# Row maxima of some tiles from a + relu(b - a), with the differences made by TensorE

## The chip, the cores and the metric

The kernel runs on one core of one Trainium2 chip. The metric is the device time of the whole program in microseconds (us), the median of several runs. The profile is one execution recorded by the hardware profiler.

## What is computed

One transformer layer on x of 4 x 2048 tokens and 256 features. The tokens are normalised, and two branches read the result: attention with 16 heads of 16 features, and a gated feed-forward of 768. Both are added to x.

```python
xn = _layernorm(x, axis=-1)
x = x + attn(xn, w_qkv, w_out) + ffn(xn, w_gate, w_up, w_down)

# in attn: q, k, v of shape (B, L, H, Dh) = (4, 2048, 16, 16), q and k rotated
scores = jnp.einsum('blhd,bmhd->bhlm', q, k) * scale
attn = jax.nn.softmax(scores, axis=-1)
out = jnp.einsum('bhlm,bmhd->blhd', attn, v).reshape(B, L, D)
```

With 4 sequences and 16 heads there are 64 score matrices of 2048 x 2048. The softmax needs the maximum of each of their rows, or a value near it, before the exponentials.

## The kernel before, in words

Each engine has its own program, and counting semaphores order them. **Stage A** (some 482 us) walks over 16 blocks of 512 tokens: layer norm, the projections to q, k and v, the rotation, the feed-forward branch. It leaves q and k as pairs of 16-bit parts in DRAM, v in SBUF, and the feed-forward result in DRAM.

**Stage B** is attention, and the change lies there alone. Its work is cut into steps, one for each tile of 128 query rows: 16 tiles a head (TILES), 64 heads (HEADS), so 1024 steps with maxima (N1), plus some at the end in which the pipeline runs empty. The function `step(c)` of each engine's program is written out for every c, and holds three layers of work, for three different tiles:

- **Maxima of tile c.** `max_half(c, half)` on TensorE (L664 to L683) forms the scores of 128 query rows against 1024 keys: two matmuls of 512 columns, one from partitions 0 to 47 (r = 0) and one from partitions 64 to 111 (r = HALF), so that they lie in different rows of the array. They fill banks 0 and 1 (half 0) or 2 and 3 (half 1) and raise `s1_full`. VectorE takes the maximum over the 1024 values with one reduction (L1289) and raises `s1_used`; `max_half` of half n waits until the reduction of half n - 2 is done. So one step has 2 reductions, a head 32 of them.
- **Scores again, transposed, for tile c - 19** (FIRST2 = TILES + LAG = 19): four matmuls of 512 columns (L739), alternately on the two groups of rows, each into the next bank of a ring of three (banks 4, 5, 6; `take_bank`, L689, waits on `s2_used` until ScalarE has done the item three before). ScalarE takes each with one exponential into `probs` (L893), in order of the ring.
- **probs times v for tile c - 21**, on TensorE (L714): per half of a step 4 matmuls of 256 columns in float32, each recorded as two, on four groups of columns, so 8 records a half. They sum into bank 7 over a head's 16 tiles.

The order on TensorE within a step is: maxima half 0; scores 0 and 1; probs times v, first part; maxima half 1; scores 2 and 3; probs times v, second part. TensorE, VectorE and ScalarE each run their own steps in that fixed order.

Once a head: when its 32 reductions are done, GpSimd (`split_max`, L1009 to L1032) turns the maxima into three 16-bit parts; TensorE transposes them in step 16h + 17 (L729), as one more item of the ring, which ScalarE copies (L880); SyncE writes them by DMA beside q (L438), and the second scores of that head, from step 16h + 19 on, need them. In step 16h + 36 ScalarE copies bank 7 out (L872); the sums are inverted in step 16h + 42 by VectorE (L1285), spread by DMA, and GpSimd divides (L1046). GpSimd's loop is, for each head h: `copy_v(h)`, `split_max(h)`, `divide(h - 1)`. Its last step before that loop is clearing `inv_rows` (L1008), once the last store of stage A has landed.

In the first head (steps 0 to 15, and on to 18) there is nothing but maxima: the second scores begin in step 19, probs times v in step 21.

Of the kernel before, what the change touches and what calls it, by code (L numbers as in the profile page):

```python
# [21 lines left out]
F16 = mybir.dt.float16  # L22
# [6 lines left out]
P = 128  # L29
# [17 lines left out]
LAG = 3  # L47
RING = 3
Y_BUFS = 8

PV_LAG = 2
PROBS = PV_LAG + 1
# [20 lines left out]
def layer_program(nc, x, w_qkv, w_out, w_gate, w_up, w_down, cos_tab, sin_tab, ident_in, out, y_dram, qk_dram, inv_dram):  # L73
# [17 lines left out]
    def sb(stack, name, shape, dt=F32):  # L91
        return stack.enter_context(nc.sbuf_tensor(name, shape, dt))

    def sem(name):
        return keep.enter_context(nc.semaphore(name))
# [100 lines left out]
    probs = sb(sB, "probs", [P, PROBS, TILES * P])  # L196

    acc_sb = sb(sB, "acc_sb", [P, 2, BANK])
    sums = sb(sB, "sums", [P, TILES])
    inv_sum = sb(sB, "inv_sum", [P, TILES])  # L200
    inv_rows = sb(sB, "inv_rows", [P, BANK])
# [72 lines left out]
    acc_saved = sem("acc_saved")  # L274
    v_ready = sem("v_ready")
    stab_step = sem("stab_step")
    sums_moved = sem("sums_moved")
    sum_inv = sem("sum_inv")
    inv_stored = sem("inv_stored")
# [34 lines left out]
        return n  # L314


    def stab_items(c):

        return 1 if head_of(c, STAB_AT) is not None else 0
# [4 lines left out]

    ring_items = [0]
    for c in range(STEPS_B):
        ring_items.append(ring_items[c] + score_items(c) + stab_items(c))

    def items_before(c):

        return ring_items[c]

    def run_steps(step):

# [159 lines left out]
    def _(pe):  # L494
# [172 lines left out]
        def max_half(c, half):  # L667

            hl, t = divmod(c, TILES)
            if t == 0 and half == 0:  # L670
                pe.wait_ge(qk_loaded[hl % SLOTS], 16 * QK_LOADS * (hl // SLOTS + 1))
            n = 2 * c + half
            if n >= 2:
                pe.wait_ge(s1_used, n - 1)
            s = hl % SLOTS
            for j in range(2):
                cols = (2 * half + j) * BANK
                r = HALF * j
                mm = pe.matmul(bank(2 * half + j), q_op[r:r + ROWS, s, t * P:(t + 1) * P], k_op[r:r + ROWS, s, cols:cols + BANK],  # L679
                               start=True, stop=True)  # L680
            mm.then_inc(s1_full, 1)

        def step(c):  # L683
# [12 lines left out]
            def weigh_v(part):  # L696

                g3 = g2 - PV_LAG
                if 0 <= g3 < N1:
                    h, t = divmod(g3, TILES)  # L700
                    if t == 0 and part == 0:
                        pe.wait_ge(v_ready, h + 1)
                        if h >= 1:
                            pe.wait_ge(acc_saved, h)
                    if part == 0:
                        pe.wait_ge(s2_used, items_before(c - PV_LAG + 1))

                    n0, n1 = part * (BANK // 2), (part + 1) * (BANK // 2)
                    if t == TILES - 1:
                        if part == 1:  # L710
                            return
                        n1 = BANK
                    for j in range(4):
                        mm = pe.matmul(bank(7)[32 * j:32 * j + 32, n0:n1], v_op[:, h % 2, t, :],  # L714
                                       probs[:, g3 % PROBS, j * BANK + n0:j * BANK + n1],
                                       start=(t == 0 and part == 0), stop=(t == TILES - 1), tile_position=(0, 32 * j))
                    if n1 == BANK:
                        mm.then_inc(pv_done, 1)

            for j in range(4):  # L720
                if j == 2:
# [32 lines left out]
    def _(act):  # L754
# [103 lines left out]
        def step(c):  # L858
# [15 lines left out]
            def take_stab(item):  # L874

                h = head_of(c, STAB_AT)
                if h >= 1:
                    act.wait_ge(stab_loaded, 32 * h)
                b = arrived(item)
                nc.scalar.activation(stabT[:, :], bank(b).bitcast(F16)[0:STAB_PARTS * TILES, 0:P], ACT.Copy).then_inc(s2_used, 1)  # L880

            g2 = c - FIRST2
            if PROBS <= g2 < N1:
# [17 lines left out]
    def _(pool):  # L901
# [139 lines left out]
        def divide(h):  # L1041
# [3 lines left out]
            pool.wait_ge(inv_spread, 64 * (h + 1))  # L1045
            nc.gpsimd.tensor_tensor(acc_sb[:, u, :], acc_sb[:, u, :], inv_rows[:, :], ALU.mult).then_inc(o_ready, 1)  # L1046

        for h in range(HEADS):
            copy_v(h)
            split_max(h, h == 0)  # L1050
            if h >= 1:
                divide(h - 1)
# [3 lines left out]
    def _(dve):  # L1056
# [218 lines left out]
        def step(c):  # L1275
            hl, t = divmod(c, TILES)

            if t == 0 and 2 <= hl < HEADS:
                dve.wait_ge(stab_step, STAB_STEPS * (hl - 2) + 2)
            h = head_of(c, INV_AT)  # L1280
            if h is not None:
                dve.wait_ge(sums_moved, 64 * (h + 1))
                if h >= 1:
                    dve.wait_ge(inv_stored, 16 * (h))
                nc.vector.reciprocal(inv_sum[:, :], sums[:, :]).then_inc(sum_inv, 1)  # L1285
            if c < N1:
                for half in range(2):
                    dve.wait_ge(s1_full, 2 * c + half + 1)
                    nc.vector.tensor_reduce(row_max[:, hl % 2, t, half:half + 1], psum[:, 2 * half * BANK:(2 * half + 2) * BANK],  # L1289
                                            AX.X, ALU.max).then_inc(s1_used, 1)  # L1290

            if c > N1 and (c - N1) % 2 == 0:
                add_y((c - N1) // 2 - 1)
# [48 lines left out]
```

## Time and profile before

| | us |
|---|---|
| three runs | 2955.6, 2955.85, 2956.34 (median 2955.85) |
| profiled execution, its own time | 2953.22 |
| profiled execution, span | 2951.4 |
| busy in the span: TensorE, VectorE, ScalarE, GpSimd | 2860.2, 2683.4, 2463.5, 522.7 |
| stage B, first matmul to the end of the span | 482.6 to 2951.4 |

The profiled execution is 2.63 us (0.09%) under the median of the runs. Times in the rows count from the start of the span. PE is TensorE's matmuls, PEld its weight loads, DVE VectorE, ACT ScalarE, POOL GpSimd, SPq the DMA issues of SyncE. A row of a timeline gives the start, the length from the first start to the last end, and how many instructions it merges.

### The profile page before, as it was taken

What the parts mean: (1) busy time and instruction counts of PE and PEld (TensorE: products, weight loads), DVE (VectorE), ACT (ScalarE), POOL (GpSimd) and SP (SyncE); (2) the same over time, 40 slices, a digit from 0 to 9 for tenths busy, and PEclk for the clock granted to TensorE, in tenths of its full rate; (3) what the DMA queues carried; (4) which work ended last, traced back from release to release, by engine and by line L of the source; (5) the groups of instructions that cost most, each with busy time, mean ns of one, the idle gap of its engine ahead of it and who ended that gap; (6) DMA issues with size and microseconds to landing.
All of it is one profiled execution on the core that took longest, in us unless ns stands there. A gap on an engine that the chain in (4) does not pass through costs nothing.

```text
span 2951.4 us, 67323 instructions
## 1 busy us (share of the span) xinstructions
PE 2860.2 (97%) x27416; PEld 1057.3 (36%) x27416; DVE 2683.4 (91%) x2910; ACT 2463.5 (83%) x4609; POOL 522.7 (18%) x1087
## 2 busy tenths in 40 slices
PE   5999997999999999999999999999999999999999
PEld 4566663233333333333333333333333333333336
DVE  6676667999999999999999999999999999999952
ACT  4545542899999999999999999999999999999972
POOL 4666662000000000000000000000000000000000
PEclk8999997899999999999999999999999999999999
DMA  3233231111111111111111111111111111111125
GB/s 108 82 105 113 91 106 51 26 32 31 31 31 30 31 31 32 31 32 31 31 31 31 31 31 31 31 31 31 31 31 31 31 31 31 31 31 31 31 63 179
DMA packets 124601, 137.14 MB, mean 46 GB/s; under 512 B 43264, under 2 KB 103296, under 8 KB 124288
## 3 DMA queue, kind: packets, MB, share of 16 engines
q1 hardware_dynamic: 124288, 132.79, 16.5%
q8 instruction: 218, 3.57, 0.5%
q14 instruction: 95, 0.78, 0.1%
HBM read 88.15 MB, written 34.08 MB: 41 GB/s over the span
## 4 chain that ended last, share of the span: by engine, by line
PE 87%; ACT 5%; DVE 5%; issue 2%; DMA 1%; SPq 0%; POOL 0%; DVEq 0%; ACTq 0%; POOLq 0%
PE psum L714 37%; PE psum L679 20%; PE psum L739 17%; PE psum L589 5%; PE psum L561 4%; ACT probs L893 3%; PE psum L662 2%; DVE row_max L1289 2%; ACT acc_sb L872 1%; PE psum L604 1%; ACT hT L796 1%; DVE stats L1061 1%; DVE xnT L1085 1%; DVE h L1213 0%; ACT silu L809 0%
## 5 line engine op out<-in xcount | busy, mean ns | idle before, releaser
L1289 DVE TENSOR_REDUCE row_max<-psum 128x1 f32<-128x1024 f32 x2048 | 2332.2, 1213 | 24.0 <-PE psum L679 23.0
L893 ACT ACTIVATE probs<-psum 128x512 f32<-128x512 f32 x4096 | 2179.2, 595 | 162.3 <-PE psum L739 59.6
L714 PE MATMUL psum<-probs,v_op 128*32 128x256 f32 x15872 | 1296.6, 398 | 0.0
L739 PE MATMUL psum<-q_op,k_op 51*128 51x512 f16 x4096 | 854.0, 381 | 19.1 <-ACT probs L893 15.6
L679 PE MATMUL psum<-k_op,q_op 48*128 48x512 f16 x4096 | 807.6, 391 | 21.3 <-DVE row_max L1289 19.8
L679 PEld LDWEIGHTS psum<-k_op,q_op 48*128 48x128 f16 x4096 | 196.6, 93 | 874.9 <-DVE row_max L1289 570.1
L714 PEld LDWEIGHTS psum<-probs,v_op 128*32 128x32 f32 x15872 | 312.4, 108 | 523.4 <-issue 484.8
L739 PEld LDWEIGHTS psum<-q_op,k_op 51*128 51x128 f16 x4096 | 365.1, 94 | 256.8 <-ACT probs L893 66.9
L1046 POOL TENSOR_TENSOR acc_sb<-acc_sb,inv_rows 128x512 f32<-128x512 f32 x64 | 81.7, 1276 | 1686.9 <-DMA inv_rows<-inv_dram 1686.9
L589 PE MATMUL psum<-xnT,wf 128*128 128x512 f16 x768 | 178.8, 379 | 0.0
L803 ACT ACTIVATE parts<-qk_rot 128x512 f16<-128x512 f32 x64 | 40.1, 627 | 147.6 <-POOL qk_rot L969 147.6
L1213 DVE SCALAR_TENSOR_TENSOR h<-psum,h_fix,silu 128x512 f32<-128x512 f32 x96 | 71.9, 749 | 95.7 <-ACT silu L809 95.4
L561 PE MATMUL psum<-wq,xnT 128*128 128x512 f16 (+1 forms) x768 | 129.9, 330 | 9.8 <-DVE y_blk L1222 8.5
L1016 POOL TENSOR_TENSOR ahead<-row_max 128x16 f32<-128x16 f32 x64 | 13.8, 215 | 490.6 <-DVE row_max L1289 490.6
L809 ACT ACTIVATE silu<-psum,gate_fix 128x512 f32<-128x512 f32 x96 | 66.5, 692 | 40.8 <-PE psum L589 40.8
L981 POOL TENSOR_TENSOR hT<-h,hT 128x512 f16<-128x512 f32 x80 | 93.2, 1174 | 38.5 <-ACT hT L796 38.5
L589 PEld LDWEIGHTS psum<-xnT,wf 128*128 128x128 f16 x768 | 72.4, 98 | 72.3 <-issue 0.2
L561 PEld LDWEIGHTS psum<-wq,xnT 128*128 128x128 f16 x768 | 74.7, 99 | 64.6 <-issue 14.4
L1272 DVE TENSOR_TENSOR y_in<-psum,y_in 128x512 f32<-128x512 f32 x32 | 22.1, 692 | 82.6 <-PE psum L662 82.6
L612 PE MATMUL psum<-wdT,hT 128*128 128x256 f16 x768 | 86.4, 272 | 9.2 <-POOL hT L981 9.2
L969 POOL TENSOR_TENSOR qk_rot<-rot_c,rot_s 128x512 f32<-128x512 f32 x64 | 81.2, 1270 | 31.3 <-DVE rot_s L1200 26.7
L612 PEld LDWEIGHTS psum<-wdT,hT 128*128 128x128 f16 x768 | 74.1, 98 | 21.1 <-ACT hT L796 12.8
(103 smaller groups left out, 1025.1 us busy)
## 6 DMA issues: line engine op xcount, KB each, us to landing
qk_dram<-staged SPq DMA_DIRECT2D x64, 256.0 KB, 4.8
q_op<-qk_dram SPq DMA_DIRECT2D x128, 128.0 KB
k_op<-qk_dram SPq DMA_DIRECT2D x128, 128.0 KB
x_ln<-in_x SPq DMA_DIRECT2D x16, 512.0 KB, 4.3
x_res<-in_x SPq DMA_DIRECT2D x16, 512.0 KB, 5.1
y_dram<-y_blk SPq DMA_DIRECT2D x16, 512.0 KB, 3.3
k_op<-qk_dram SPq DMA_DIRECT2D x128, 64.0 KB
q_op<-qk_dram SPq DMA_DIRECT2D x128, 64.0 KB
```

The costliest lines, as they stand in the source:

```text
L561: mm = pe.matmul(dst, xnT[:, xp, c, t * P:(t + 1) * P], wqkvT[:, wp, c, e0:e1], start=(c == 0 and n == 0), stop=(c == KT - 1 and n == 2))
L589: mm = pe.matmul(bank(dst), w[:, wp, c, j * P:(j + 1) * P], xnT[:, xp, c, :], start=(c == 0 and n == 0), stop=(c == KT - 1 and n == len(ff ...
L612: mm = pe.matmul(bank(DOWN_BANK[t], D), hT[:, hp, j, t * P:(t + 1) * P], wdT[:, wp, j, :], start=(j == 0 and n == 0), stop=(j == HT - 1 an ...
L679: mm = pe.matmul(bank(2 * half + j), q_op[r:r + ROWS, s, t * P:(t + 1) * P], k_op[r:r + ROWS, s, cols:cols + BANK], start=True, stop=True)
L714: mm = pe.matmul(bank(7)[32 * j:32 * j + 32, n0:n1], v_op[:, h % 2, t, :], probs[:, g3 % PROBS, j * BANK + n0:j * BANK + n1], start=(t == ...
L739: pe.matmul(bank(b), k_op[r:e, h % SLOTS, t * P:(t + 1) * P], q_op[r:e, h % SLOTS, j * BANK:(j + 1) * BANK], start=True, stop=True).then_i ...
L893: nc.scalar.activation(probs[:, g2 % PROBS, j * BANK:(j + 1) * BANK], bank(b), ACT.Exp, scale=to_score).then_inc(s2_used, 1)
L969: nc.gpsimd.tensor_tensor(qk_rot[:, t % 2, :], rot_c[:, t % 2, :], rot_s[:, t % 2, :], ALU.add).then_inc(qk_ready, 1)
L981: nc.gpsimd.tensor_tensor(hT[:, 1, j, :], h32[:, j % H_BUFS, :], hT[:, 0, j, :], ALU.subtract).then_inc(hlo_ready, 1)
L1046: nc.gpsimd.tensor_tensor(acc_sb[:, u, :], acc_sb[:, u, :], inv_rows[:, :], ALU.mult).then_inc(o_ready, 1)
L1213: nc.vector.scalar_tensor_tensor(h32[:, j % H_BUFS, :], bank(PAIR_BANK[BLK + j] + 1), h_fix[:, j:j + 1], silu[:, j % 2, :], ALU.mult, ALU. ...
L1289: nc.vector.tensor_reduce(row_max[:, hl % 2, t, half:half + 1], psum[:, 2 * half * BANK:(2 * half + 2) * BANK], AX.X, ALU.max).then_inc(s1 ...
```

## The change

In 26 + 63 of the 2048 halves, the second matmul of `max_half` (b, keys 512 to 1023 of the half) is left out. These are both halves of tiles 3 to 15 of the first head (26), and half 1 of tile 8 of each other head (63). In their place TensorE forms b - a in a bank of the ring, one step ahead, as two matmuls that accumulate: q times b's keys, and q times the negated keys of a (`k_neg`), both from partitions 64 to 111. ScalarE turns that into relu(b - a) in `over` (two buffers), and VectorE adds a (512 values in PSUM) and `over`, taking the maximum of the sums, which is the row maximum over a and b. GpSimd makes `k_neg` for each head: for the first from both halves (1024 values a partition), for the others from half 1 (512 values).

```diff
+DIFF_FROM = 3
+DIFF_TILES = (8,)
...
+    diffs = [(c, half) for c in range(DIFF_FROM, TILES) for half in range(2)]
+    diffs += [(TILES * h + t, 1) for h in range(1, HEADS) for t in DIFF_TILES]
...
-        ring_items.append(ring_items[c] + score_items(c) + stab_items(c))
+        ring_items.append(ring_items[c] + len(diff_halves(c)) + score_items(c) + stab_items(c))
...
-            for j in range(2):
+            for j in range(1 if (c, half) in diff_number else 2):
...
+            for half in diff_halves(c):
+                h, t = divmod(c + 1, TILES)
+                pe.wait_ge(neg_ready, h + 1)
+                b = take_bank(item)
+                q_tile = q_op[HALF:HALF + ROWS, h % SLOTS, t * P:(t + 1) * P]
+                n0 = (2 * half + 1) * BANK
+                pe.matmul(bank(b), q_tile, k_op[HALF:HALF + ROWS, h % SLOTS, n0:n0 + BANK], start=True, stop=False)
+                pe.matmul(bank(b), q_tile, k_neg[HALF:HALF + ROWS, h % 2, half, :], start=False, stop=True).then_inc(s2_full, 1)
+                item += 1
...
+            for half in diff_halves(c):
+                d = diff_number[c + 1, half]
+                if d >= 2:
+                    before_at, before_half = diffs[d - 2]
+                    act.wait_ge(s1_used, 2 * before_at + before_half + 1)
+                b = arrived(item)
+                nc.scalar.activation(over[:, d % 2, :], bank(b), ACT.Relu).then_inc(s2_used, 1)
+                item += 1
...
+        def negate(h):
+            pool.wait_ge(qk_loaded[h % SLOTS], 16 * QK_LOADS * (h // SLOTS + 1))
+            if h >= 2:
+                pool.wait_ge(s1_full, 2 * TILES * (h - 1))
+            first = 0 if h == 0 else 1
+            halves = k_op[:, h % SLOTS, :].rearrange("p (a b n) -> p a b n", a=2, b=2)
+            nc.gpsimd.tensor_scalar(k_neg[:, h % 2, first:2, :], halves[:, first:2, 0, :], -1.0, None, ALU.mult).then_inc(neg_ready, 1)
+
+        pool.wait_ge(rows_cleared, 1)
+        negate(0)
         for h in range(HEADS):
             copy_v(h)
+            if h + 1 < HEADS:
+                negate(h + 1)
             split_max(h, h == 0)
...
+                    d = diff_number.get((c, half))
+                    if d is not None:
+                        dve.wait_ge(s2_used, diff_item(c, half) + 1)
+                        nc.vector.tensor_tensor_reduce(over[:, d % 2, :], bank(2 * half), over[:, d % 2, :], 1.0, LOWEST,
+                                                       ALU.add, ALU.max, row_max[:, hl % 2, t, half:half + 1]).then_inc(s1_used, 1)
+                        continue
```

In order, the parts are: the list of the halves, the numbering of the ring's items (the difference comes first in its step), `max_half`, TensorE's step (behind `max_half(c, 0)` and ahead of the scores), ScalarE's step (ahead of the exponentials), GpSimd, and VectorE's step. `k_neg` and `over` are new buffers of stage B alone.

## Rows read from the trace of the kernel before

**Rows 1.** The page: busy share in 40 equal slices.
```profile
PE   5999997999999999999999999999999999999999
...
DVE  6676667999999999999999999999999999999952
ACT  4545542899999999999999999999999999999972
```

**Rows 2.** Groups of instructions, stretch 540 to 2840 us: line, engine, shapes, count | busy us, mean ns | idle before.
```profile
L1289 DVE TENSOR_REDUCE row_max<-psum 128x1 f32<-128x1024 f32 x1998 | 2275.3, 1213 | 21.2 <-PE psum L679 20.3
L893 ACT ACTIVATE probs<-psum 128x512 f32<-128x512 f32 x3996 | 2127.2, 595 | 135.8 <-PE psum L739 33.5
L714 PE MATMUL psum<-probs,v_op 128*32 128x256 f32 (+1 forms) x15480 | 1262.9, 398 | 0.0
L739 PE MATMUL psum<-q_op,k_op 51*128 51x512 f16 x3996 | 826.8, 380 | 15.7 <-ACT probs L893 15.6
L679 PE MATMUL psum<-k_op,q_op 48*128 48x512 f16 x3996 | 778.1, 386 | 0.0
```

**Rows 3.** Timeline, a step in the middle of a head and the start of the next.
```profile
1655.52 0.39 PE L679 MATMUL psum<-k_op,q_op 48*128 48x512 f16 x2
1655.53 0.23 PEld L739 LDWEIGHTS psum<-q_op,k_op 51*128 51x128 f16 x2
...
1655.75 0.38 PE L739 MATMUL psum<-q_op,k_op 51*128 51x512 f16 x2
...
1656.06 0.64 PE L714 MATMUL psum<-probs,v_op 128*32 128x256 f32 x8
...
1656.63 0.39 PE L679 MATMUL psum<-k_op,q_op 48*128 48x512 f16 x2
...
1656.86 0.41 PE L739 MATMUL psum<-q_op,k_op 51*128 51x512 f16 x2
...
1657.20 0.64 PE L714 MATMUL psum<-probs,v_op 128*32 128x256 f32 x8
...
1657.77 0.39 PE L679 MATMUL psum<-k_op,q_op 48*128 48x512 f16 x2
```

**Rows 4.** Timeline, VectorE alone, a head and the start of the next.
```profile
1636.94 12.53 DVE L1289 TENSOR_REDUCE row_max<-psum 128x1 f32<-128x1024 f32 x11 [0.31 <-PE psum L679]
1649.39 0.24 DVE L1285 RECIPROCAL inv_sum<-sums 128x16 f32<-128x16 f32 x1
1649.55 23.88 DVE L1289 TENSOR_REDUCE row_max<-psum 128x1 f32<-128x1024 f32 x21
1673.74 12.53 DVE L1289 TENSOR_REDUCE row_max<-psum 128x1 f32<-128x1024 f32 x11 [0.31 <-PE psum L679]
```

**Rows 5.** Timeline, second half of the step with the transpose of the maxima.
```profile
1665.62 0.39 PE L679 MATMUL psum<-k_op,q_op 48*128 48x512 f16 x2
...
1666.10 0.64 PE L739 MATMUL psum<-q_op,k_op 51*128 51x512 f16 x2
1666.27 0.27 ACT L880 ACTIVATE stabT<-psum 48x128 f16<-48x128 f16 x1
1666.35 0.09 PEld L739 LDWEIGHTS psum<-q_op,k_op 51*128 51x128 f16 x1 [0.16 <-ACT probs L893]
1666.53 1.08 ACT L893 ACTIVATE probs<-psum 128x512 f32<-128x512 f32 x2
...
1667.24 0.39 PE L679 MATMUL psum<-k_op,q_op 48*128 48x512 f16 x2
```

**Rows 6.** Timeline, start of stage B: TensorE and GpSimd.
```profile
486.62 0.52 POOL L1008 MEMSET inv_rows<- 128x512 f32 x1 [9.93 <-DMA y_dram<-y_blk]
...
487.09 0.40 POOL L1039 COPY v_op<-v_space 128x256 f32<-128x256 f32 x1
...
487.77 0.61 PE L679 MATMUL psum<-k_op,q_op 48*128 48x512 f16 x2 [0.52 <-DVE row_max L1289]
```

**Rows 7.** Granted clock by stage: us, busy of PE, PEld, DVE, ACT, POOL (count), PEclk, DMA share, GB/s.
```profile
483.50:519.30 35.80, 18.85 (x62) 3.26 (x62) 35.80 (x32) 0.00 (x0) 0.87 (x2) 0.50 0.02 7
519.30:526.10 6.80, 3.87 (x13) 0.73 (x13) 6.80 (x8) 1.55 (x2) 2.17 (x9) 0.50 0.03 5
526.10:534.70 8.60, 8.60 (x42) 1.96 (x42) 7.23 (x8) 6.20 (x12) 0.00 (x0) 0.50 0.36 71
...
540.00:2840.00 2300.00, 2284.25 (x23534) 712.98 (x23531) 2278.83 (x2060) 2164.36 (x4120) 213.03 (x620) 1.00 0.13 31
```

**Rows 8.** Timeline, the maxima and scores of the lower clock.
```profile
526.11 0.61 PE L739 MATMUL psum<-q_op,k_op 51*128 51x512 f16 x2 [0.40 <-DMA q_op<-stabT]
526.51 0.63 PE L679 MATMUL psum<-k_op,q_op 48*128 48x512 f16 x2
```

**Rows 9.** Groups by shape, whole span: nearest durations for the new instructions.
```profile
L1272 DVE TENSOR_TENSOR y_in<-psum,y_in 128x512 f32<-128x512 f32 x32 | 22.1, 692 | 82.6 <-PE psum L662 82.6
L1154 DVE TENSOR_REDUCE down_max<-v_space 128x1 f32<-128x1536 f32 x1 | 1.8, 1752 | 0.0
L943 POOL CAST v_space<-v_space 128x1536 f32<-128x1536 int32 x1 | 1.5, 1462 | 2.9 <-DMA v_space<-in_w_down 2.9
L981 POOL TENSOR_TENSOR hT<-h,hT 128x512 f16<-128x512 f32 x80 | 93.2, 1174 | 38.5 <-ACT hT L796 38.5
L893 ACT ACT_TABLE_LOAD x1 | 1.3, 1283 | 0.0
```

**Rows 10.** Who waited for whom, stretch 540 to 2840 us: us in total, times, longest.
```profile
PEld psum L679 <- DVE row_max L1289: 531.7, 1291, 0.4
...
POOL ahead L1016 <- DVE row_max L1289: 452.3, 62, 35.4
```

More of the change, by code:

```diff
@@ L49 @@
 Y_BUFS = 8
+LOWEST = -3.0e38
+DIFF_FROM = 3
+DIFF_TILES = (8,)
 PV_LAG = 2
@@ L198, in layer_program @@
     acc_sb = sb(sB, "acc_sb", [P, 2, BANK])
+    k_neg = sb(sB, "k_neg", [P, 2, 2, BANK], F16)
+    over = sb(sB, "over", [P, 2, BANK])
     sums = sb(sB, "sums", [P, TILES])
@@ L276, in layer_program @@
     stab_step = sem("stab_step")
+    neg_ready = sem("neg_ready")
     sums_moved = sem("sums_moved")
@@ L314, in sequence_of, with diff_halves @@
         return n
+    diffs = [(c, half) for c in range(DIFF_FROM, TILES) for half in range(2)]
+    diffs += [(TILES * h + t, 1) for h in range(1, HEADS) for t in DIFF_TILES]
+    diff_number = {at: d for d, at in enumerate(diffs)}
+    def diff_halves(c):
+        return [half for half in range(2) if (c + 1, half) in diff_number]
     def stab_items(c):
@@ L326, in layer_program, with diff_item @@
     for c in range(STEPS_B):
-        ring_items.append(ring_items[c] + score_items(c) + stab_items(c))
+        ring_items.append(ring_items[c] + len(diff_halves(c)) + score_items(c) + stab_items(c))
     def items_before(c):
         return ring_items[c]
+    def diff_item(c, half):
+        return ring_items[c - 1] + diff_halves(c - 1).index(half)
     def run_steps(step):
```

## The prediction

> **What bounds the kernel now.** The page's slices [rows 1] show three engines at 90% or more from about 520 us to 2800 us, so busy shares don't name the bound. The change takes work from VectorE and gives it to TensorE and ScalarE; all hangs on which of them paces stage B.
>
> The groups of the steady stretch [rows 2] tell more. Ahead of the matmuls of the maxima (L679), the only ones that wait for VectorE's reductions, TensorE sat idle for 0.0 us in 2300; ahead of the scores (L739) for 15.7 us, for ScalarE; VectorE sat 20.3 us waiting for TensorE. The list of waits seems to say the opposite, 531.7 us of weight loads waiting for a reduction [rows 10]. But a weight load runs beside the matmuls ahead of it, so its idle time is no time of TensorE's; the matmul groups decide.
>
> The timeline of a step [rows 3] says why. TensorE's starts are 1655.52 (maxima), 1655.75 (scores, 0.23 later), 1656.06 (probs times v, 0.31 later), 1656.63 (0.57 later), then the same again to 1657.77: a step is **2.25 us**, with no hole. VectorE needs 2.26: 21 reductions in 23.88 us, one of them 1.21 long, make (23.88 - 1.21) / 20 = 1.13 us each, two a step [rows 2, 4]. It looks slower, yet over a head it is not: in the 1673.74 - 1636.94 = 36.80 us of a head it did 32 reductions and a reciprocal, 32 x 1.13 + 0.24 = 36.4, and stood 0.31 us for TensorE [rows 4], which loses time in a few steps of each head (below). **TensorE paces a head, VectorE follows some 0.3 to 0.4 us behind.** A VectorE with less to do shortens nothing there.
>
> The first head is different. From 483.5 to 519.3 VectorE is busy all of 35.80 us, TensorE 18.85 at the lower clock (0.50, so 1.2 GHz), ScalarE not at all [rows 7]. There VectorE is the bound.
>
> **Part 1: 63 halves in the steady heads, tile 8, half 1.** Taken from TensorE: the second matmul of a pair. Two matmuls on different rows of the array start together and take the time of one, as the pair in [rows 3] does (2 in 0.39 us, the next work 0.23 after), so this saves 0. Taken from VectorE: about 1.13 - 0.61 = 0.5 us (below), worth 0, as shown.
>
> Added to TensorE, in step 16h + 7: two matmuls of 512 columns, both on partitions 64 to 111, so one after the other. The nearest row is the step from maxima to scores, 0.23 us [rows 3]. Count from the maxima's start as 0: first difference matmul at 0.23, second at 0.45, score 0 beside it (other rows), score 1 at 0.68. Before, score 1 started at 0.23. So **+0.45 us**.
>
> Added to ScalarE: a relu of 512 values. An exponential lasts 0.60 and the next starts 0.49 after it (two in 1.08) [rows 5]; I take the same. The second difference matmul ends at 0.45 + 0.38 = 0.83; relu from 0.87, the exponentials of scores 0 and 1 from 1.37 and 1.86. TensorE, 0.45 late, has maxima half 1 at 1.56 and wants scores 2 and 3 at 1.79. But the ring holds three, and score 3 needs the bank of score 0, whose exponential ends at 1.37 + 0.60, so score 3 starts at about 2.01: **+0.23 us** of waiting. The step with the transposed maxima is the only one today with a fifth item, and shows it: the weight load of its score 3 waits 0.16 us for ScalarE, and from maxima to maxima that half takes 1667.24 - 1665.62 = 1.62 us where a half takes 1.11 to 1.14 [rows 3, 5], +0.49 for an item whose ScalarE part lasts only 0.27. In the next step ScalarE has caught up (its four exponentials take 1.98 of 2.25).
>
> Together 0.45 + 0.23 = **0.68 us a head, 63 x 0.68 = 42.8 us**. Behind TensorE's late step stands VectorE, which has slack; nothing is due by DMA then.
>
> The bounds of this term. Below: no wait on the ring, 0.45, so 28.4 us. Above: both weight loads stand bare, as ahead of probs times v (0.31 in place of 0.23), with 0.05 more for the new wait on `neg_ready`: 0.68 + 2 x 0.08 + 0.05 = 0.89, 56 us.
>
> How many weight loads are bare also has a rule. The row first: score 1's weights go into the rows of the array that the running maxima matmul uses, both weight loads begin in 1655.53 to 1655.76, while it runs, and the scores start on time [rows 3]. The Trainium skill, "TensorE: Matmul & The Clock Gate", section "Part 3: Packing small matmuls — row/col tiling", says that a weight load overlaps a running matmul only where the row groups differ; the trace doesn't agree. It is a rival below.
>
> **Part 2: 26 halves in the first head.** VectorE's add with maximum has two operands of 512. A reduction of 1536 lasts 1.75, of 1024 1.21 [rows 2, 9], so 512 elements cost 0.54, and a reduction of 512 would last 0.68; the add of PSUM and SBUF lasts 0.69 [rows 9]. Taken: 0.69 long, 0.61 from start to start. It can't be under 0.6 by this slope; were two operands to cost twice, it is 1.13, as now.
>
> Three things can pace a step here. VectorE: 2 x 0.61 = 1.2. Relu and add share two buffers, so the relu for tile c + 1 waits for the add of tile c: 0.60 + 0.69, with 0.1 for two hand-overs, make 1.4 us a step, whatever the clock. TensorE: four difference matmuls in a row on the same rows (the maxima's single ones run beside them), 4 x 0.23 = 0.9 at the full clock, and 4 x 0.40 to 0.43 = 1.7 at the lower one, where maxima follow scores by 0.40 [rows 8]. Today the clock rose 8.6 us after TensorE had become gap-free [rows 7]; here it is gap-free from step 2 on. I take four steps at 1.7 and nine at 1.4: 19.4 us in place of 13 x 2.26 = 29.4, **-10.0 us**.
>
> Against it stands a late start. `negate(0)` waits until `inv_rows` is cleared, from 486.62, next start 487.09 [rows 6]. It handles 1024 values a partition: by the cast, 1462 ns for 1536, 1.0 us; by the subtraction, 1174 for 512, 2.3 [rows 9]; I take 1.3, nearer the cast, which has one operand too. TensorE in step 2 stands at the difference for tile 3 until 488.4, and behind that wait is `max_half(2, 1)`, which ran at 487.77. It now goes beside the fourth difference matmul, 488.45 + 3 x 0.43 = 489.7, and is done 0.61 later; VectorE then begins at 490.3 where it began at 488.7: **+1.6 us** (+1.3 to +2.6).
>
> So part 2 is **-8.4 us**. Bounds: no loss at the start and the full clock at once, 13 x (1.4 - 2.26) = -11; VectorE's add as slow as today, +2.
>
> **Part 3: what else moves.** GpSimd's other 63 `negate` calls, 0.5 to 1.2 us each, stand ahead of `split_max`; cover: GpSimd waits there 452.3 / 62 = 7.3 us a head for VectorE's last reduction [rows 10]. Without that cover each would put the second scores of a head back by its length. Copying v and the DMA queues see nothing. Steps 16 to 18 keep 2.26 each; their light load [rows 7] will probably bring the lower clock back for step 19, as today, so 0 (-2 to +2).
>
> **Sum.** 42.8 - 8.4 = **+34.4 us**. Against the profiled execution: 2953.22 + 34.4 = 2987.6; the median stands 2.63 over that, so **2990.2 us**.
>
> **Rivals.**
> - *VectorE paces the steady heads.* For it: its 2.26 a step against TensorE's 2.25, and the 531.7 us of weight loads. Then a half saves 0.5 us as long as it isn't TensorE's turn: -63 x 0.48 - 8.4 = -39, **2917 us**, faster. It decides once TensorE's idle time ahead of L679 is over 0.5 us a head; the row has 0.0 [rows 2]. Chance 0.04.
> - *The two matmuls slip into TensorE's schedule for nothing,* the ring doesn't wait, and only part 2 counts: **2947 us**. The 0.08 by which probs times v starts later behind the scores than scores behind maxima is all the room that I see. 0.04.
> - *Part 1 costs a third of what I say,* cancelling part 2: about **2956**. 0.04.
> - *Bare weight loads* on same rows, 0.31 from start to start in place of 0.23: 2 x 0.08 x 63 = 10 more, **3000 us**. 0.12. It is what the page's rule makes of it.
> - *ScalarE changes its table* from exponential to relu and back: 2 x 1.28 us [rows 9] x 63 = 161 more, **3151 us**. Against it: ScalarE copies too (L880) between exponentials [rows 5], with only that one load for L893 in the trace. 0.02. The Trainium skill, "ScalarE: Activation LUTs", section "Table sets: the hidden batching unit", puts relu into every set; no row shows relu.
> - The forecast: 0.74.
>
> **Numbers.** A measurement of this kernel can tell 0.2%, 5.9 us, from no change. Faster: 0.04 + 0.04 = 0.08. Same: 0.04. Slower: 0.88. The range takes the bounds of the forecast: low 28.4 - 11 = +17, rounded down to 2970 us; high, 56 - 8 = +48, and bare loads, 3005 us. Left out are both faster cases, no change, the tables, and a little of the forecast: under 0.2.
>
> **What would show it.** Right: steps 16h + 7 of 2.9 us and all others of 2.25; the groups of L679 still without idle time; VectorE's idle time up by about 1.2 us a head, for TensorE; weight loads of score 3 in that step waiting for ScalarE; in the first head steps near 1.4 and the clock at 1.00 by about 495 us, VectorE through with it near 511 where it was about 519.3. Wrong: a head shorter than 36.8 us, or idle time of TensorE for VectorE anywhere after 540 us, or a first head as long as now.

## The result and the profile after

The changed kernel takes 2992.1 us (median of 4 runs, 2991.48 to 2993.57) where the kernel before takes 2955.72 (4 runs): **ratio 1.0124, 95% interval 1.0108 to 1.014**, slower. The forecast was 2990.2. The profiled execution took 2991.48 us of its own, 38.3 more than that of before; its span is 2989.7.

The same groups as in [rows 2], in the stretch from 540 to 2870 us of the changed kernel. Columns: line, engine, shapes, count | busy us, mean ns | idle before.

```profile
L1351 DVE TENSOR_REDUCE row_max<-psum 128x1 f32<-128x1024 f32 x1925 | 2210.1, 1214 | 79.3 <-PE psum L702 78.9
L935 ACT ACTIVATE probs<-psum 128x512 f32<-128x512 f32 x3973 | 2111.1, 596 | 131.2 <-PE psum L772 43.4
...
L772 PE MATMUL psum<-q_op,k_op 51*128 51x512 f16 x3972 | 862.1, 380 | 15.8 <-ACT probs L935 15.6
L702 PE MATMUL psum<-k_op,q_op 48*128 48x512 f16 x3910 | 774.0, 386 | 0.0
```

The maxima (now L702) still have 0.0 us of idle time ahead of them: the row shows no wait of TensorE for VectorE. VectorE's idle time for TensorE rose from 20.3 to 78.9 us. It has less to do, and stands idle more.

The cost sits in one step a head. This is step 16h + 7 of one head, TensorE and ScalarE, from its maxima to those of the next step, with the two exponentials before it (timeline of the changed kernel: start us, length us, engine, line). Compare [rows 3].

```profile
1694.64 1.08 ACT L935 ACTIVATE probs<-psum 128x512 f32<-128x512 f32 x2
...
1695.13 0.39 PE L702 MATMUL psum<-k_op,q_op 48*128 48x512 f16 x2
...
1695.36 0.38 PE L772 MATMUL psum<-q_op,k_op 51*128 51x512 f16 x1
1695.36 0.38 PE L749 MATMUL psum<-k_op,q_op 48*128 48x512 f16 x1
1695.37 0.09 PEld L750 LDWEIGHTS psum<-k_neg,q_op 48*128 48x128 f16 x1
1695.58 0.38 PE L750 MATMUL psum<-k_neg,q_op 48*128 48x512 f16 x1
1695.77 0.09 PEld L772 LDWEIGHTS psum<-q_op,k_op 51*128 51x128 f16 x1 [0.32 <-ACT probs L935]
1695.80 0.38 PE L772 MATMUL psum<-q_op,k_op 51*128 51x512 f16 x1
1696.06 0.60 ACT L921 ACTIVATE over<-psum 128x512 f32<-128x512 f32 x1 [0.33 <-PE psum L750]
...
1696.10 0.64 PE L737 MATMUL psum<-probs,v_op 128*32 128x256 f32 x8
1696.55 2.06 ACT L935 ACTIVATE probs<-psum 128x512 f32<-128x512 f32 x4
...
1696.67 0.39 PE L702 MATMUL psum<-k_op,q_op 48*128 48x512 f16 x2
...
1696.90 0.68 PE L772 MATMUL psum<-q_op,k_op 51*128 51x512 f16 x2
1697.11 1.23 DVE L1351 TENSOR_REDUCE row_max<-psum 128x1 f32<-128x1024 f32 x1 [0.20 <-PE psum L702]
1697.19 0.09 PEld L772 LDWEIGHTS psum<-q_op,k_op 51*128 51x128 f16 x1 [0.40 <-ACT probs L935]
1697.51 0.64 PE L737 MATMUL psum<-probs,v_op 128*32 128x256 f32 x8
...
1698.09 0.39 PE L702 MATMUL psum<-k_op,q_op 48*128 48x512 f16 x2
```

The step lasts 1698.09 - 1695.13 = 2.96 us in place of 2.25. Its first half takes 1.54 in place of 1.11, and two things meet in it. The two difference matmuls follow each other by 0.22 us (1695.36, 1695.58), which puts score 1 at 1695.80. And score 1's weight load waits until 1695.77 for an exponential (0.32 <-ACT): the ring. With one item more in it, score 1 needs the bank of score 3 of the step before, whose exponential ends at 1695.72; without the item it needed that of score 2, which is done half a microsecond earlier. In the second half the last score should start with its partner at 1696.90; its weight load waits until 1697.19 for an exponential (0.40 <-ACT): the ring again. VectorE, at 1697.11, waits for TensorE.

The first head. Timeline of its start, TensorE, GpSimd and VectorE; compare [rows 6].

```profile
485.65 0.52 POOL L1050 MEMSET inv_rows<- 128x512 f32 x1 [8.60 <-DMA y_dram<-y_blk]
486.27 2.79 POOL L1097 TENSOR_SCALAR k_neg<-k_op 128x1024 f16<-128x1024 f16 x1
```

```profile
489.11 0.61 PE L749 MATMUL psum<-k_op,q_op 48*128 48x512 f16 x1 [1.34 <-POOL k_neg L1097]
```

```profile
491.46 1.23 DVE L1351 TENSOR_REDUCE row_max<-psum 128x1 f32<-128x1024 f32 x1 [2.10 <-PE psum L702]
492.60 0.68 DVE L1348 CUSTOM_DVE_ANT_0 over<-psum,over 128x512 f32<-128x512 f32 x1
493.21 0.08 DVE L1348 DVE_READ_ACCUMULATOR2_ANT row_max<- 128x1 f32 x1
```

The negation of 1024 values a partition takes 2.79 us, TensorE waits for it, and VectorE stands for 2.10 us. Its add with maximum is recorded as two instructions, 0.68 and 0.08 us. And the granted clock by stage, to be laid beside [rows 7]:

```profile
489.10:513.90 24.80, 24.20 (x80) 7.89 (x81) 17.89 (x52) 15.52 (x26) 1.76 (x2) 0.50 0.00 1
513.90:520.40 6.50, 3.92 (x15) 0.78 (x15) 6.48 (x8) 1.55 (x2) 2.16 (x9) 0.50 0.01 3
520.40:529.10 8.70, 8.32 (x40) 1.87 (x40) 8.00 (x7) 6.02 (x12) 0.00 (x0) 0.50 0.26 65
529.10:540.00 10.90, 10.90 (x115) 3.43 (x112) 9.56 (x10) 9.62 (x20) 1.50 (x1) 1.00 0.06 23
```

TensorE is busy 24.20 of 24.80 us, and the clock stays at 0.50 (1.2 GHz) through all of it.

### The profile page after: what moved, and what is told of

It reads as the page before. It is cut to its first block, busy times and chain, and to the rows that moved or that the text cites. A ratio compares the mean times of both kernels' runs of the same rounds, so it can differ in the third digit from the quotient of the medians.

```text
span 2989.7 us, 68070 instructions
## 1 busy us (share of the span) xinstructions
PE 2910.4 (97%) x27505; PEld 1072.4 (36%) x27505; DVE 2655.9 (89%) x2999; ACT 2505.7 (84%) x4698; POOL 617.1 (21%) x1151
## 3 DMA queue, kind: packets, MB, share of 16 engines
q8 instruction: 219, 3.59, 0.5%
## 4 chain that ended last, share of the span: by engine, by line
PE 88%; ACT 5%; DVE 3%; issue 2%; DMA 1%; POOL 0%; SPq 0%; DVEq 0%; ACTq 0%; POOLq 0%
PE psum L737 36%; PE psum L702 21%; PE psum L772 18%; PE psum L611 5%; PE psum L583 4%; ACT probs L935 3%; PE psum L684 2%; ACT acc_sb L905 1%; PE psum L626 1%; PE psum L750 1%; ACT hT L829 1%; DVE stats L1116 1%; DVE xnT L1140 1%; DVE h L1268 0%; ACT silu L842 0%
## 5 line engine op out<-in xcount | busy, mean ns | idle before, releaser
L1351 DVE TENSOR_REDUCE row_max<-psum 128x1 f32<-128x1024 f32 x1959 | 2249.3, 1214 | 85.0 <-PE psum L702 84.6
L772 PE MATMUL psum<-q_op,k_op 51*128 51x512 f16 x4096 | 894.8, 381 | 18.4 <-ACT probs L935 15.6
L702 PE MATMUL psum<-k_op,q_op 48*128 48x512 f16 x4007 | 808.3, 390 | 7.0 <-DVE row_max L1351 4.6
L702 PEld LDWEIGHTS psum<-k_op,q_op 48*128 48x128 f16 x4007 | 196.8, 93 | 854.3 <-issue 464.7
L1023 POOL TENSOR_TENSOR hT<-h,hT 128x512 f16<-128x512 f32 x80 | 93.3, 1175 | 38.3 <-ACT hT L829 38.3
L1097 POOL TENSOR_SCALAR k_neg<-k_op 128x512 f16<-128x512 f16 (+1 forms) x64 | 97.1, 1517 | 17.2 <-DMA k_op<-qk_dram 17.1
L921 ACT ACTIVATE over<-psum 128x512 f32<-128x512 f32 x89 | 53.1, 597 | 42.0 <-PE psum L750 34.2
```

What stands on the lines that cost most here:

```text
L772: pe.matmul(bank(b), k_op[r:e, h % SLOTS, t * P:(t + 1) * P], q_op[r:e, h % SLOTS, j * BANK:(j + 1) * BANK], start=True, stop=True).then_i ...
L1023: nc.gpsimd.tensor_tensor(hT[:, 1, j, :], h32[:, j % H_BUFS, :], hT[:, 0, j, :], ALU.subtract).then_inc(hlo_ready, 1)
L1097: nc.gpsimd.tensor_scalar(k_neg[:, h % 2, first:2, :], halves[:, first:2, 0, :], -1.0, None, ALU.mult).then_inc(neg_ready, 1)
```

## The experiments

In what follows a step's length is the time from its first maxima matmul to that of the next, from the trace's records; the table gives the median over the same step of the heads 4 to 62, the mean length of these heads, and the sums for the beginning. Each row is one execution.

```
us                           16h+7  16h+11  mean head   steps 0-16  16-19  19-32
before                       2.247  2.247   36.86       35.80       6.70   31.62
after                        2.951  2.247   37.55       30.79       6.45   31.92
e1 first head only           2.247  2.247   36.87       32.27       6.46   32.61
e2 later heads only          2.951  2.247   37.57       35.80       6.70   31.96
e3 longer VectorE            2.247  2.256   37.00       35.80       6.70   32.27
e4 difference as an extra    2.951  2.247   37.56       35.80       6.70   32.80
e5 short relu                2.649  2.247   37.27       35.80       6.70   32.04
e6 one matmul                2.735  2.247   37.35       35.81       6.70   32.82
e7 two tiles                 2.951  2.950   38.27       35.80       6.70   33.15
e8 both groups of rows       2.247  2.247   36.86       29.99       6.45   31.75
e9 early negation            2.247  2.247   36.86       27.13       6.45   32.58
e10 from tile 1              2.247  2.247   36.87       25.77       6.45   32.39
e11 filled, 128 rows         2.247  2.247   36.86       36.35       6.70   33.08
e12 filled, 48 rows          2.247  2.247   36.85       39.35       7.29   32.22
```

**The two parts apart.** The first head alone:

```diff
-DIFF_TILES = (8,)
+DIFF_TILES = ()
...
-            if h + 1 < HEADS:
+            if h + 1 < HEADS and DIFF_TILES:
```

> Only the 26 halves of the first head are changed; the 63 later ones and their negations on GpSimd are as before the change. Theory (VectorE paces the first head, TensorE the others): the first head gains the 5 us that the changed kernel's steps 0 to 16 showed (30.8 in place of 35.8 us), all else stays, so about 2951 us, ratio 0.998. Rival (the first head's gain is given back before step 32, since the later stages wait for the same DMA and the same rise of the clock): 2955 to 2956, ratio 1.000.

Measured: 2949.07 us against 2954.23, ratio 0.9984 (0.9975 to 0.9993). The theory holds. Steps 0 to 16 take 32.27 us in this execution, 1.5 more than in that of the changed kernel, since GpSimd got its turn later: its memset started at 487.13 in place of 485.65, when the last store of stage A had landed, so the negated keys came at 490.5, and VectorE stood 3.59 us and not 2.10:

```profile
487.13 0.52 POOL L1050 MEMSET inv_rows<- 128x512 f32 x1 [9.94 <-DMA y_dram<-y_blk]
```

```profile
492.93 1.22 DVE L1351 TENSOR_REDUCE row_max<-psum 128x1 f32<-128x1024 f32 x1 [3.59 <-PE psum L702]
```

The later heads alone:

```diff
-DIFF_FROM = 3
+DIFF_FROM = 16
```

> Only the 63 halves of the later heads are changed. Theory: every step 16h + 7 takes 2.95 us and all others 2.25, so 63 x 0.70 = 44 us more, about 3000 us, ratio 1.015. Rival (part of the loss comes from the first head or its clock): under 2992.

Measured: 2998.48 us, ratio 1.0153 (1.0137 to 1.0168), +44.3 us. As the theory has it: 63 x 0.704 = 44.4 us.

**Is VectorE's time worth anything?** More of it, in the kernel before:

```diff
+    spare = sb(keep, "spare", [P, 64])
...
+                    if hl >= 1 and t == 8 and half == 1:
+                        nc.vector.tensor_reduce(spare[:, hl:hl + 1], psum[:, 2 * BANK:2 * BANK + 192], AX.X, ALU.max)
                     nc.vector.tensor_reduce(row_max[:, hl % 2, t, half:half + 1], psum[:, 2 * half * BANK:(2 * half + 2) * BANK],
```

> The kernel before, with one more reduction of 192 values on VectorE in step 16h + 8 of each later head, whose result nobody reads: 0.2 x 1.05 + 0.06, about 0.26 us of VectorE. Theory (VectorE has 0.3 to 0.4 us of room in each head): 0 to +2 us, ratio 1.000. Rival (VectorE paces the steady heads): 63 x 0.26 = +16 us, ratio 1.0055.

Measured: 2962.4 us, ratio 1.0029 (1.0018 to 1.004), +8.2 us. Neither theory's number. Groups of this run, 540 to 2840 us:

```profile
L1292 DVE TENSOR_REDUCE row_max<-psum 128x1 f32<-128x1024 f32 x1990 | 2265.2, 1211 | 19.3 <-PE psum L680 18.9
L1291 DVE TENSOR_REDUCE spare<-psum 128x1 f32<-128x192 f32 x63 | 21.8, 346 | 0.0
```

```profile
L680 PE MATMUL psum<-k_op,q_op 48*128 48x512 f16 x3980 | 775.1, 386 | 2.1
```

The added reduction lasts 0.346 us, 0.26 from start to start (0.08 of it overlaps, as with the long ones). The mean head grows by 0.14. So VectorE's room was 0.26 - 0.14 = **0.12 us a head**, not the 0.31 that it stands idle: the steps after 16h + 10 grow to VectorE's 2.262, since TensorE at 2.247 has caught up with it until it must wait. VectorE's idle time of 18.9 us is as before, in the one place of the head where TensorE loses time. Room and idle time are two things. And of the 8.2 us that TensorE now loses to VectorE, the idle time ahead of its maxima (L680) shows 2.1. Waits of some hundredths of a microsecond hardly appear there, probably because matmul records overlap (in [rows 3] the maxima last 0.39 and the next work starts after 0.23).

Less of it is the other side. The difference is made, and its gain is not taken:

```diff
-            for j in range(1 if (c, half) in diff_number else 2):
+            for j in range(2):
...
-                    if d is not None:
+                    if False:
```

> As the run with the later heads alone, but TensorE keeps the second matmul of the pair and VectorE reduces all 1024 values as before: the difference and the relu are made and not read, so VectorE saves nothing. Theory (the pair costs no more than one matmul, VectorE's half microsecond is worth nothing): the same time as the run of the later heads alone, within 1 us, about 3000 us. Rival (VectorE's saving is worth something and the second matmul of the pair costs something): 63 x 0.5 = 32 us more for the one, 63 x 0.23 = 14 us more for the other.

Measured: 2997.3 us, ratio 1.0148 (1.0132 to 1.0164); the run of the later heads alone has 2998.48. Step 16h + 7 is 2.951 in both. **VectorE's saved half microsecond a head is worth nothing** beside the added items, nor does leaving out the pair's second matmul gain anything. No run makes VectorE's work shorter and nothing else; that this would gain nothing in the kernel before rests on the step, which stays at TensorE's 2.247 us though VectorE needs 2.262, and on the 0.0 us ahead of L679.

**What the 0.70 us is made of.** Both runs start from the one just shown. The relu on 32 of 512 columns:

```diff
-                nc.scalar.activation(over[:, d % 2, :], bank(b), ACT.Relu).then_inc(s2_used, 1)
+                nc.scalar.activation(over[:, d % 2, 0:32], bank(b, 32), ACT.Relu).then_inc(s2_used, 1)
```

> As the run with the difference as an extra (2997.3 us, steps 16h + 7 of 2.95), but the relu takes 32 of the 512 columns, so that ScalarE's part is short (186 + 32 x 0.83 ns by the slope, about 0.2 us in place of 0.6); the two matmuls stay. Theory (0.45 of the 0.70 us is TensorE's two matmuls, 0.23 the wait of score 3 for ScalarE through the ring of three): the wait shrinks with ScalarE's part, steps 16h + 7 of 2.70 to 2.75 us, total about 2983. Rival (all 0.70 us lies on TensorE, for instance in bare weight loads): 2.95 and 2997 as before.

Measured: 2977.8 us, ratio 1.0083 (1.0067 to 1.0098). The relu lasts 0.197 us there:

```profile
L921 ACT ACTIVATE over<-psum 128x32 f32<-128x32 f32 x63 | 12.4, 197 | 21.2 <-PE psum L750 20.6 <-PE psum L772 0.6
```

Step 16h + 7 takes 2.649 us, even less than expected. Its first half, from maxima to maxima, keeps the 1.54 us that it has with the long relu (1.11 in the kernel before); the second falls from 1.41 to 1.11 (1.14 before). So 0.30 of the 0.70 us is the wait of score 3, which the relu's length makes.

One matmul in place of two:

```diff
-                pe.matmul(bank(b), q_tile, k_op[HALF:HALF + ROWS, h % SLOTS, n0:n0 + BANK], start=True, stop=False)
-                pe.matmul(bank(b), q_tile, k_neg[HALF:HALF + ROWS, h % 2, half, :], start=False, stop=True).then_inc(s2_full, 1)
+                pe.matmul(bank(b), q_tile, k_op[HALF:HALF + ROWS, h % SLOTS, n0:n0 + BANK], start=True, stop=True).then_inc(s2_full, 1)
```

> As the run with the difference as an extra, but with one matmul in place of two (no negated keys), and the relu of all 512 columns. Theory: one matmul costs 0.23 us, the wait on the ring stays as long as the relu, so steps 16h + 7 of 2.72 us, total about 2983. Rival (a second matmul on the same rows costs a bare weight load too, 0.31 or more): steps of 2.64 or less, total 2978 or less. Rival (ScalarE alone sets the step): 2.95 as before.

Measured: 2984.4 us, ratio 1.0104 (1.0088 to 1.0119); the step takes 2.735, 0.216 us less. That is the theory's number, but not for its reason. The step of one head (timeline of this run, in which L749 is the one matmul, L771 the scores and L920 the relu):

```profile
1658.23 0.39 PE L702 MATMUL psum<-k_op,q_op 48*128 48x512 f16 x2
...
1658.46 0.38 PE L749 MATMUL psum<-k_op,q_op 48*128 48x512 f16 x1
1658.87 0.09 PEld L771 LDWEIGHTS psum<-q_op,k_op 51*128 51x128 f16 x1 [0.40 <-ACT probs L934]
1658.87 0.39 PE L771 MATMUL psum<-q_op,k_op 51*128 51x512 f16 x1
1658.93 0.60 ACT L920 ACTIVATE over<-psum 128x512 f32<-128x512 f32 x1
...
1659.76 0.39 PE L702 MATMUL psum<-k_op,q_op 48*128 48x512 f16 x2
...
1660.07 0.09 PEld L771 LDWEIGHTS psum<-q_op,k_op 51*128 51x128 f16 x1 [0.20 <-ACT probs L934]
...
1660.96 0.39 PE L702 MATMUL psum<-k_op,q_op 48*128 48x512 f16 x2
```

The first half takes 1.53 us, as good as the 1.54 with two matmuls. TensorE could have begun score 1 at 1658.68, 0.22 after the one matmul; its weight load waits until 1658.87 for an exponential of the step before. The gain lies in the second half, 1.20 in place of 1.41: the relu begins 0.22 us earlier after the step's start (0.71 in place of 0.92), so score 3 gets its bank that much earlier. **So the ring sets all of the 0.49 us by which this step is too long,** 0.42 at score 1 and 0.07 at score 3; TensorE's one matmul would have let score 1 start earlier. With two matmuls the first half's excess, 0.43 us, has two causes of the same length, the ring and TensorE's row of matmuls; the ring alone would make it, and whether the matmuls alone would, no run shows.

**Twice the dose:**

```diff
-DIFF_FROM = 3
-DIFF_TILES = (8,)
+DIFF_FROM = 16
+DIFF_TILES = (8, 12)
```

> Only the later heads, with tiles 8 and 12 of each changed in place of tile 8. Theory (each such half adds 0.70 us to TensorE, VectorE has ever more room): steps 16h + 7 and 16h + 11 of 2.95, 88 us over the kernel before, about 3043. Rival (part of the first one's cost is paid once a head, or the second one's saving on VectorE counts): under 3030.

Measured: 3041.44 us, ratio 1.0297 (1.0282 to 1.0313), +87.1 us; both steps take 2.95. The cost is one for each half that is changed.

**The first head, spread over both groups of rows** (the edit starts from the run with the first head alone):

```diff
-                r = HALF * j
+                r = HALF * (half if (c, half) in diff_number else j)
...
-                q_tile = q_op[HALF:HALF + ROWS, h % SLOTS, t * P:(t + 1) * P]
+                r = HALF * (1 - half)
+                q_tile = q_op[r:r + ROWS, h % SLOTS, t * P:(t + 1) * P]
```

(and `k_op` and `k_neg` from row r on).

> Only the first head, as in the first run of this study (2949.1 us), but the work is spread over both groups of array rows: half 0 has its difference on partitions 64 to 111 and its single maxima matmul on 0 to 47, half 1 the other way round, so that a step is three matmuls long on each in place of four. Theory (four matmuls in a row at the lower clock make the 1.71 us steps): 3 x 0.43 = 1.28 at the lower clock, then the chain of relu and add paces at 1.4, steps 3 to 14 save 0.3 us each, about 3.6 us, to 2945.5; if the clock rises with more of the array at work, the same 1.4. Rival (the relu's chain or VectorE paces already): 1.71 and 2949 as before.

Measured: 2946.49 us against 2954.39, ratio 0.9975 (0.9964 to 0.9985). The steps alternate between 1.52 and 1.64 us where they took 1.71: shorter, so four matmuls in a row were the pace, but not 1.4. VectorE's timeline has the rest:

```profile
495.35 0.69 DVE L1349 CUSTOM_DVE_ANT_0 over<-psum,over 128x512 f32<-128x512 f32 x1 [0.38 <-PE psum L702]
495.96 0.08 DVE L1349 DVE_READ_ACCUMULATOR2_ANT row_max<- 128x1 f32 x1
495.96 0.69 DVE L1349 CUSTOM_DVE_ANT_0 over<-psum,over 128x512 f32<-128x512 f32 x1
496.58 0.08 DVE L1349 DVE_READ_ACCUMULATOR2_ANT row_max<- 128x1 f32 x1
496.82 0.69 DVE L1349 CUSTOM_DVE_ANT_0 over<-psum,over 128x512 f32<-128x512 f32 x1 [0.16 <-PE psum L702]
```

It waits for single maxima matmuls (0.16 to 0.38 us), which at the lower clock last 0.60 and start only when VectorE has freed their bank. The clock stayed at 0.50. The intervals of this run and of the first head alone overlap; the step lengths tell the two apart, the totals don't.

**The late start.** GpSimd negates into a slot of the q buffer that is free until step 17, before it waits for the stores of stage A:

```diff
-    k_neg = sb(sB, "k_neg", [P, 2, 2, BANK], F16)
+    k_neg = q_op[:, 3:4, :].rearrange("p a (b n) -> p a b n", n=BANK)
...
+        negate(0)
         pool.wait_ge(down_full, BLK * NBLK)
...
         pool.wait_ge(rows_cleared, 1)
-        negate(0)
```

> As the run with both groups of rows (2946.5 us; its step 2 takes 4.72 us in place of 2.26, because TensorE waits for the negated keys), but these are made while GpSimd still waits for stage A's last store, into a slot of the q buffer that is free until step 17. Theory (the late start is GpSimd's alone): step 2 takes 2.3 to 2.6 us, steps 0 to 16 some 27.7 us in place of 30.0, total about 2944, ratio 0.9967. Rival (ScalarE, which also waits for the store, keeps the first relu late): step 2 or 3 still 1 us or more too long, total 2945 to 2946.5.

Then tiles 1 and 2 as well:

```diff
-DIFF_FROM = 3
+DIFF_FROM = 1
...
-    over = sb(sB, "over", [P, 2, BANK])
+    over = q_op[:, 2, :].bitcast(F32).rearrange("p (a n) -> p a n", a=2)
...
-        act.wait_ge(y_out, 16 * NBLK)
-        act.wait_ge(staged_out, 16 * N_STAGED * NBLK)
...
             g2 = c - FIRST2
+            if c == TILES:
+                act.wait_ge(y_out, 16 * NBLK)
+                act.wait_ge(staged_out, 16 * N_STAGED * NBLK)
```

> As the run before it, with tiles 1 and 2 changed too (DIFF_FROM = 1), the relu's result in another free slot of the q buffer, and ScalarE's wait for stage A's stores put off until step 16. Theory: two more steps fall from 2.26 to about 1.6 us, steps 0 to 16 some 26.4 us, total about 2943, ratio 0.996. Rival (the steps behind them wait for loads or for the rise of the clock, so that an earlier end of the first head is given back before step 32): no change from the run before it.

Measured: 2945.72 us (0.997, 0.9959 to 0.998) and 2945.08 us (0.9969, 0.9957 to 0.9981). Step 2 is back at 2.26 in the first of them, and steps 0 to 16 take 27.13 and 25.77 us, as the theory has it. But of the 2.86 us won there by the first of the two, the total shows 0.8, and of the next 1.36 it shows 0.6, both less than the intervals can tell. The table's last column shows part of the rest: steps 19 to 32 take 32.58 and 32.39 in place of 31.75, because step 22 takes 3.3 in place of 2.48, still at the lower clock. That this comes of the earlier start, as the rival has it, isn't shown. Step 22 takes 3.30 in the run with the longer VectorE too, where all up to there is as before, and 2.64 in the kernel before. It hangs on when the clock rises after the first score: after 10.3 and 10.2 us here, 10.2 with the longer VectorE, 8.6 in the kernel before [rows 7, 8], 8.3 in the run with both groups of rows. With one execution of each, the rival stays open. These are the fastest versions found, all three faster than the kernel before, by 0.25 to 0.31%, and not to be told from each other.

**Why the clock didn't rise.** Two runs of the kernel before, with TensorE's idle time in the first head filled by matmuls that nobody reads; first with all 128 rows, then with 48 (`identh[0:ROWS, :]` and `k_op[0:ROWS, 0, 0:BANK]` in the lines below):

```diff
             mm.then_inc(s1_full, 1)
+            if 2 <= c < STAB_AT:
+                for f in range(2):
+                    pe.matmul(bank(4 + f), identh[0:P, :], k_op[0:P, 0, 0:BANK], start=True, stop=True)
```

> The kernel before, with two matmuls of 512 columns over all 128 rows behind each pair of maxima in steps 2 to 16, whose results nobody reads, so that TensorE has no idle time in the first head. Question: why did the clock stay at 0.50 through 30 us of the changed kernel's first head, in which TensorE was without a gap? Theory (the granted clock follows how much of the array works, and matmuls on 48 rows of one group are too little): the clock rises to 1.00 within the first head, some 9 us after step 2; steps 19 to 32 then take 30 us in place of 31.6; total 2953 to 2956. Rival (gap-free work of any size lifts it, or nothing in this stretch does): the clock behaves alike in this run and the next.

> As the run before it, but the two added matmuls take 48 rows, partitions 0 to 47. Theory: the clock stays at 0.50 until the scores begin, as in the changed kernel; with 3 x 0.43 us in a row a half is 1.28 us in place of 1.13 through steps 2 to 16, so the first head takes 4.5 us longer, total about 2960. Rival: the clock rises as in the run before.

Measured: 2955.32 us, ratio 1.0003 (0.9994 to 1.0012), and 2957.29 us, ratio 1.0011 (1.0002 to 1.002). The clock is in the windows: us, busy time of PE, PEld, DVE, ACT, POOL (count), granted clock, DMA share, GB/s. With 128 rows:

```profile
490.00:512.00 22.00, 18.75 (x81) 4.18 (x80) 21.69 (x20) 0.00 (x0) 0.00 (x0) 0.97 0.00 1
512.00:519.00 7.00, 5.74 (x25) 1.26 (x24) 7.00 (x7) 0.00 (x0) 0.00 (x0) 1.00 0.00 0
519.00:525.00 6.00, 3.37 (x17) 0.93 (x17) 6.00 (x7) 1.55 (x2) 2.19 (x9) 1.00 0.00 0
525.00:539.00 14.00, 13.13 (x70) 2.64 (x68) 11.36 (x10) 8.47 (x16) 0.00 (x0) 0.52 0.20 59
```

With 48 rows:

```profile
490.00:512.00 22.00, 22.00 (x71) 9.24 (x69) 21.14 (x18) 0.00 (x0) 0.00 (x0) 0.50 0.00 1
```

TensorE without any gap on 48 rows keeps 0.50; with gaps (18.75 of 22) on 128 rows it has 0.97. The theory holds for the clock, though the rise came 4.4 us after the start of step 2 and not 9. The other executions agree: the mean granted clock of the whole program is 0.992 to 0.996 in the ten with 128 rows, 0.987 to 0.990 in the ten with 48. For the time it was of no use: with 128 rows the clock was full in the first head, where it pays nothing, and fell again in the light steps behind the filling, so that steps 19 to 32 took 33.08 us, not the expected 30. With 48 rows a half takes 1.28, and the first head 3.55 us longer.

## Why the prediction was right, and where it missed

**The steady heads: the pace right, the total right in part by luck.** The claim that TensorE paces and VectorE's gain is worth nothing stands on the run with the difference as an extra and on the steps of 2.247 us, which stay although VectorE needs 2.262. The row on which the prediction rests it, no idle time ahead of L679, points the same way but is blunt: with the longer VectorE the total grew by 8.2 us and that row by 2.1.

The cost per head was given as 0.45 for TensorE's two matmuls ahead of score 1 and 0.23 for the ring at score 3, together 0.68. Measured are 0.43 in the first half of the step and 0.27 in the second, together 0.70, so 63 halves cost 44.4 us, forecast 42.8. The step that failed is the 0.45: the prediction let only score 3 wait on the ring. Score 1 waits on it too, for the exponential of the last score of the step before, and that alone makes 0.42 us, as the run with one matmul shows. The matmuls come to the same time by chance. By the prediction's terms one matmul fewer shortens the first half by 0.23 us; it shortened it by 0.01, and the second half by 0.21.

**"VectorE follows some 0.3 to 0.4 us behind": missed by a factor of three.** The room is 0.12 us a head. The step took VectorE's idle time for its room. The sign was safe since TensorE's longer step gives VectorE more room still, yet a change that added 0.3 us to VectorE would have been called free, and it isn't.

**The first head: right in sign, 3.4 us too good.** The profiled execution gained 5.0 us in steps 0 to 16, and the forecast was 8.4. Two steps failed. "Four steps at 1.7 and nine at 1.4" took the clock to rise for TensorE's being gap-free; it stayed at 0.50 and the steps at 1.71 until tile 15. The rivals had no place for this, the bounds of the term did. And `negate(0)` took 2.79 us, outside the bounds of 1.0 to 2.3 that stood on other instructions, so that VectorE stood 2.10 us and not 1.6. Even that was luck: GpSimd's memset, which waits for a store, came 2.5 us after stage B's first matmul in this execution (485.65, 483.12), and 4.0 us after it in that of the kernel before (486.62, 482.60) and in that of the first head alone (487.13, 483.11). In the last VectorE stood 3.59 us, and steps 0 to 16 gained 3.5 us.

**The sum.** Of the 38.3 us between the two profiled executions, 63 halves make 44.4, steps 0 to 16 -5.0, steps 16 to 19 -0.25, steps 19 to 32 +0.3 - 0.7 = -0.4 (step 22 takes 2.25 and not 2.64), which leaves -0.45 for stage A and the rest. The misses of the two parts, +1.6 and +3.4, are of one sign, and the forecast of the difference, 34.4, was 3.9 too low. That the median came within 1.9 us of the forecast is luck: the sum adds 2.63 us from profiled execution to median, and in the changed kernel that distance is 0.62.

**The rivals.** VectorE as the pace: fallen. The matmuls for nothing: fallen, the step takes 2.95. "A third of what I say" had a slip in its sum, as a third of 42.8 less 8.4 is +5.9 and 2962 us, and only a fifth would cancel part 2; it fell all the same. Bare weight loads: fallen, the two difference matmuls follow each other by 0.22 us on the same rows, and the weights of the second are loaded from 1695.37 on, while the first runs from 1695.36 for 0.38 us. Where the Trainium skill ("TensorE: Matmul & The Clock Gate", section "Part 3: Packing small matmuls — row/col tiling") lets weight loads overlap only on other row groups, the measurement decides against it here. A change of tables: none; the trace has the same three loads of 1283 ns as before, with 89 relus in it. The Trainium skill ("ScalarE: Activation LUTs", section "Table sets: the hidden batching unit") puts relu into every table set, and the trace agrees.

Of GpSimd's other 63 `negate` calls the prediction said 0.5 to 1.2 us; they took 1.50. The cover held: GpSimd still waited 347.3 us in 62 heads for VectorE's last reduction.

What was to be seen in the profile was seen, but for the clock and the first head's steps near 1.4, for "VectorE through near 511" (GpSimd, which waits for it, starts at 514.70), and for VectorE's idle time, up by 0.9 us a head and not 1.2.

## What to carry to other kernels

Before work is moved from a busy engine to another, find out which of them sets the step. Here VectorE was 99% busy and its own step was the longer one (2.262 against 2.247 us), and relieving it still paid nothing, as a pause once a head let it catch up. The idle time of the engine that would have to wait is a first sign, but a blunt one: with VectorE's work made longer it showed 2.1 of the 8.2 us lost. An engine's idle time isn't its room either; only adding work to it shows the room.

One more item in a ring of three makes each later item wait for a later one of the consumer's. The producer pays for this beyond what the item costs by itself: one added matmul, 0.22 us long from start to start, made the step 0.49 us longer. And where two causes come to the same time, taking one away gains nothing; look at what the next instruction waits for, not only at whether a sum of durations fits.

Where the same edit has a part in another stage with another bound, as the first head here, keep that part alone: it made the kernel 0.16% faster as it stood, and 0.25 to 0.31% with the work spread over both groups of rows, while the whole made it 1.2% slower.

## What was not expected of the hardware

The granted clock did not follow TensorE's busy time: 24.20 busy of 24.80 us on 48-row matmuls stayed at 0.50, and so did 22.00 of 22.00 in the first head of the kernel before filled up with matmuls on 48 rows, while 18.75 of 22.00, filled up with matmuls on 128 rows, had 0.97. The add with maximum on VectorE costs 0.68 us and a reading of the accumulator of 0.08, 0.61 us from start to the reading's start. GpSimd negates 16-bit values at 1497 ns for 512 and 2787 ns for 1024, far slower by the element than its cast of 1536 in 1462 ns [rows 9].
